# Packed expert numbers, sixty own rows and a ring of 24 rows in a routed feed-forward stage

**Profile.** How to read it: one execution, slowest core, us unless ns; L and a number is a source line. 1 busy time by engine, 2 the same in 40 slices (tenths; PEclk the granted TensorE clock), 3 DMA queues, 4 the chain that set the end, 5 groups by cost and what they waited for, 6 DMA issues and landing times.

```text
span 439.0 us, 6947 instructions
## 1 busy us (share of the span) xinstructions
PE 383.2 (87%) x1927; PEld 264.9 (60%) x1928; DVE 311.7 (71%) x829; ACT 223.8 (51%) x415; POOL 206.7 (47%) x229
## 2 busy tenths in 40 slices
PE   8999999999939989987665699899999978789983
PEld 7788888888829989955432344444444434345462
DVE  3399878887884879888667367765666666646993
ACT  2432645555432334865764367677667655557210
POOL 2002110211141006999677777726777777770700
PEclk9999999999968998996966599999999999999998
DMA  7400843341313067330865121109421111110058
GB/s 167 116 0 16 212 134 102 106 117 46 92 47 92 3 186 198 95 93 0 347 213 141 54 54 51 48 24 343 130 52 50 54 54 53 51 51 12 0 132 239
DMA packets 53016, 43.63 MB, mean 99 GB/s; under 512 B 20686, under 2 KB 45980, under 8 KB 52732
## 3 DMA queue, kind: packets, MB, share of 16 engines
q1 hardware_dynamic: 44276, 32.09, 25.0%
q0 software_dynamic: 4416, 9.05, 7.4%
q10 hardware_dynamic: 4296, 2.15, 1.8%
HBM read 34.86 MB, written 8.42 MB: 99 GB/s over the span
## 4 chain that ended last, share of the span: by engine, by line
PE 49%; issue 29%; DVE 11%; ACT 5%; POOL 3%; DVEq 1%; POOLq 0%; ACTq 0%
PE P L898 26%; PE P L834 6%; DVE BIG L1612 3%; PE P L872 3%; PE P L671 3%; DVE H L1728 2%; POOL rs L542 2%; PE P L1003 2%; PE P L663 2%; PE P L646 1%; PE P L680 1%; PE P L753 1%; ACT P L1210 1%; DVE arena L1586 1%; ACT arena L1202 1%
## 5 line engine op out<-in xcount | busy, mean ns | idle before, releaser
L898 PE MATMUL P<-w1T,arena 128*128 x276 | 130.7, 610 | 12.9 <-DVE BIG L1612 7.9
L1612 DVE TENSOR_TENSOR BIG<-BIG,P 128x512 f32 x138 | 94.9, 688 | 59.8 <-ACT P L1210 44.1
L1210 ACT ACTIVATE P<-P 128x512 f32<-128x512 f32 x138 | 80.3, 582 | 54.4 <-PE P L898 54.4
L586 POOL DMA_INDIRECT arena<-table,arena x90 | 85.8, 953 | 37.1 <-issue 26.8
L898 PEld LDWEIGHTS P<-w1T,arena 128*128 128x128 f32 x276 | 48.9, 193 | 62.7 <-issue 61.9
L542 POOL TENSOR_TENSOR rs<-ve,mhalf 123x4 f32<-123x4 f32 x16 | 17.9, 1117 | 107.9 <-DVE ve L1282 107.9
L586 POOL DMA_INDIRECT XN<-table,arena x48 | 47.9, 999 | 16.3 <-issue 14.3
L1044 ACT ACTIVATE arena<-P 128x492 f32<-128x492 f32 x48 | 27.8, 582 | 50.5 <-PE P L628 50.4
L628 PE MATMUL P<-xh,wh 128*128 128x498 f32 x144 | 42.5, 404 | 0.0
L628 PE MATMUL P<-xl,wh 128*128 128x498 f32 x144 | 40.6, 390 | 0.0
L628 PE MATMUL P<-xh,wl 128*128 128x498 f32 x144 | 40.5, 390 | 0.0
(11 more groups left out here) (235 smaller groups left out, 600.7 us busy)
## 6 DMA issues: line engine op xcount, KB each, us to landing
arena<-kpad SPq DMA_DIRECT2D x16, 492.0 KB, 4.1
XN<-in_L_ffn_w SPq DMA_DIRECT2D x1, 4096.0 KB, 16.6
arena<-in_x SPq DMA_DIRECT2D x16, 224.0 KB
table<-XN SPq DMA_DIRECT2D x4, 896.0 KB
BIG<-table SPq DMA_DIRECT2D x1, 2048.0 KB, 8.3
out<-H SPq DMA_DIRECT2D x8, 224.0 KB
out<-H ACTq DMA_DIRECT2D x8, 224.0 KB
arena<-table,arena POOLq DMA_INDIRECT x90, 2.5
```

Source lines behind the costliest of these rows:

```text
L586: pool.indirect_dma_start(out=row_of(n), out_offset=None, in_=table[0:(QA * QB + 1) * TROW, :] if n < NA else table[:, :], in_offset=bass. ...
L898: nc.tensor.matmul(bank[:, :], stat, w1T[:, bass.ds(e * FF, FF)], start=True, stop=True).then_inc(expert_mm, 1)
L1210: nc.scalar.activation(bank[:, :], bank[:, :], ACT.Silu).then_inc(silu_done, 1)
L1612: v.tensor_tensor(at, at, bank[:, :], ALU.add).then_inc(esum_step, 1)
```

**Old kernel.**

| what | value |
|---|---|
| time, median of 3 (range) | 440.49 us (439.39 to 440.69) |
| profiled execution: time, span | 440.74 us, 439.0 us |
| busy over the span: PE, DVE, ACT, POOL | 87%, 71%, 51%, 47% |
| gathers (L586) in `XN` x48, in the ring x90: mean of one | 999 ns, 953 ns |
| accumulations (L1612) x138: busy, mean of one | 94.9 us, 688 ns |
| silu (L1210) x138: busy, mean of one | 80.3 us, 582 ns |
| expert matmuls (L898) x276: busy | 130.7 us |
| start of one group of three tiles to the next, chain of waits, 283.95 to 307.19 us | 2.90 us |
| twelve tiles, chain of waits, 327.13 to 340.13 us; 24 tiles, 361.90 to 391.83 us | 13.0 us; 29.9 us |

**Computes.**

```python
h = _L0_tok_ref(x, kernel)                         # gated conv of width 3, recurrence over time
h = h + _L0_attn_ref(_layernorm(h), A, B, h0)      # long convolution, gelu
h = h + _L0_ffn_ref(_layernorm(h), gate, w1, w2)

def _L0_ffn_ref(hidden_states, gate_weight, w1, w2):   # E=16 experts, FF=512, D=128
    x = hidden_states.reshape(-1, D)                   # 64 * 123 tokens
    top_vals, top_idx = jax.lax.top_k(x @ gate_weight.T, 2)
    routing_w = jax.nn.softmax(top_vals, axis=-1)
    mask = jnp.any(top_idx[:, :, None] == jnp.arange(E)[None, None, :], axis=1)
    h = jax.nn.silu(jnp.einsum('td,efd->tef', x, w1))
    counts = jnp.sum(mask, axis=0)
    h_mean = jnp.einsum('tef,te->ef', h, mask.astype(h.dtype)) / jnp.maximum(counts, 1)[:, None]
    y_mean = jnp.where((counts > 0)[:, None], jnp.einsum('ef,edf->ed', h_mean, w2), 0.0)
    return jnp.einsum('tk,tkd->td', routing_w, y_mean[top_idx]).reshape(B, S, D)
```

**Change tried.** The first list is cut to a multiple of six tiles (NA = 42, NB = 96). The expert numbers of six tiles are multiplied with powers of 16 where the tile ends are compared, summed by one reduce into a word, and TensorE and VectorE load one word for six tiles and take the number out of it by shift and mask. The unrolled part grows from 48 to 60 tiles, each with a row of its own in `XN`. The loop has three passes of 24 tiles, and its ring has 24 rows, the 12 new ones in `BIG`.

```diff
--- before.py
+++ after.py
@@ -48,22 +48,25 @@
 NTOK = B * T
 
 NT = (2 * NTOK + E * (SLOT - 1)) // SLOT
-UNROLL = 12
+UNROLL = 24
 GG = 3
-GSLOTS = 4
+GSLOTS = 8
 GBUF = GG * GSLOTS
 QA = 2
-NA = -(-(2 * QA * QB * T - E * (SLOT - 1)) // SLOT)
+REGS = 6
+NA = -(-(2 * QA * QB * T - E * (SLOT - 1)) // SLOT) // REGS * REGS
 NB = NT - NA
-UNROLLED = 4 * UNROLL
-REGS = 6
+UNROLLED = 60
 OUT_OF_LIST = 999.0
 OB = 8
 OG = 4
 ON_ACT = 16
 PER_Q = ON_ACT // OG
 BITS = 8
-assert NT % GG == 0 and UNROLL % GBUF == 0 and NT <= 256 and NA <= UNROLLED
+PASSES = (NT - REGS - UNROLLED) // UNROLL
+assert NT % GG == 0 and UNROLL == GBUF and NT <= 256 and NA <= UNROLLED <= B
+assert UNROLLED + PASSES * UNROLL == NT - REGS and UNROLLED % REGS == 0 and UNROLL % (2 * REGS) == 0
+assert E <= 16 and 16 ** REGS <= 2 ** 24 and NT % REGS == 0
 
 
 def groups():
@@ -180,7 +183,7 @@
         gl = carve(2, CG, B)
         x2T = carve(2, 4, T)
         GTs = x2T.rearrange("p k b t -> p (k b t)")[:, 0:2 * GG * SLOT].rearrange("p (k n) -> p k n", k=2)
-        G = carve(GBUF - NCHUNK, D)
+        G = carve(4, D)
         st2 = carve(B, 6)
         mm2 = carve(3, B)
         ve2 = carve(B)
@@ -203,7 +206,7 @@
         HBx = carve(2 * NCHUNK * NB, dt=BF16)
         HBA = HBx[:, 0:4 * QA * NA].rearrange("p (k c n) -> p k c n", k=2, c=2 * QA)
         HBB = HBx.rearrange("p (k c n) -> p k c n", k=2, c=NCHUNK)
-        rows = [G[:, n] for n in range(GBUF - NCHUNK)] + [arena[:, at + n * D:at + (n + 1) * D] for n in range(NCHUNK)]
+        rows = [G[:, n] for n in range(4)] + [arena[:, at + n * D:at + (n + 1) * D] for n in range(NCHUNK)]
         cntP = carve(NCHUNK, dt=BF16)
         Ri = carve(2, NCHUNK, dt=I32)
         Rlo = carve(NCHUNK)
@@ -214,7 +217,9 @@
         tiles_f = carve(2)
         begin, taken, left = carve(1), carve(1), carve(1)
         tend = carve(1)
-        eid = carve(NT, dt=I32)
+        eidf = carve(NT // REGS)
+        eid = carve(NT // REGS, dt=I32)
+        pow16 = carve(NB)
         small = carve(2, E)
         y = carve(E)
         yrep = carve(HB, E)
@@ -227,6 +232,7 @@
         mask = BIG[:, at:at + B * E // 2].bitcast(BF16).rearrange("p (q n) -> p q n", q=NQ)
         at += B * E // 2
         ohl.append(BIG[:, at:at + QB * 128].bitcast(BF16).rearrange("p (n s) -> p n s", s=128))
+        rows += [BIG[:, at + n * D:at + (n + 1) * D] for n in range(GBUF - len(rows))]
 
         RTh, RTl = (a[:, :, 0:4 * T].rearrange("p h (g t) -> p h g t", g=4) for a in (xh, xl))
         yh, yl = (a[:].rearrange("p w n -> p (w n)")[:, 0:HB * D].rearrange("p (b d) -> p b d", b=HB) for a in (wh, wl))
@@ -577,6 +583,9 @@
             norms(0)
             for i in range(7):
                 pool.memset(powers[:, i:i + 1], 2 ** i)
+
+            for k in range(REGS):
+                pool.memset(pow16.rearrange("p (n k) -> p n k", k=REGS)[:, :, k], 16.0 ** k)
             pool.memset(powers[:, 7:8], 2 ** 24).then_inc(pool_const, 1)
             norms(1)
             norms(2)
@@ -881,14 +890,15 @@
                 g_transposes(g, (gathered[slot], 16 * sum(GROUPS[i][1] for i in users)),
                              [row_of(n) for n in range(first, first + count)])
 
-            regs = [[pe.alloc_register(f"pe_expert{k}_{j}") for j in range(REGS)] for k in range(2)]
-
-            def load_experts(block, at):
-
-                pe.load(regs[block % 2], eid[0:1, bass.ds(at, REGS)])
+            words = [pe.alloc_register(f"pe_experts{k}") for k in range(2)]
+
+            def load_experts(parity, block):
+
+                pe.load(words[parity], eid[0:1, bass.ds(block, 1)])
 
             def expert(n, bank, stat, k):
-                e = pe.snap(regs[k // REGS % 2][k % REGS], min_val=0, max_val=E - 1)
+                word = pe.snap(words[k // REGS % 2], min_val=0, max_val=16 ** REGS - 1)
+                e = (word >> (4 * (k % REGS))) & 15
                 if not isinstance(n, int) or n >= len(XP):
                     pe.wait_ge(esum_step, n - 5)
                 elif n == 4:
@@ -903,7 +913,7 @@
                 if n % REGS == 0 and n + REGS < NT:
                     if n + 2 * REGS > NA:
                         pe.wait_ge(eid_ready, 2)
-                    load_experts(n // REGS + 1, n + REGS)
+                    load_experts((n // REGS + 1) % 2, n // REGS + 1)
                 g = next(i for i, (first, count) in enumerate(GROUPS) if first <= n < first + count)
                 pe.wait_ge(GT_ready, g + 1)
                 j = n - GROUPS[g][0]
@@ -974,24 +984,25 @@
                         mm = nc.tensor.transpose(PRT[:, k * T:(k + 1) * T],
                                                  L[0:T, b:b + HB].rearrange("p b e -> p (b e)"), ident[0:T, 0:T])
                     mm.then_inc(RT_mm, 1)
-            with pe.Fori(UNROLLED // UNROLL, NT // UNROLL) as i:
-                for j in range(UNROLL // GG):
-                    g = i * (UNROLL // GG) + j
+            with pe.Fori(0, PASSES) as i:
+                for j in range(GSLOTS):
+                    n = i * UNROLL + (UNROLLED + j * GG)
+                    g = i * GSLOTS + (EARLY_GROUPS + j)
                     slot = (j + 1) % GSLOTS
-                    nth = i - UNROLLED // UNROLL + (j + 1) // GSLOTS
-                    g_transposes(g + 1, (gathered[slot], 16 * GG * (nth + 2)), rows[slot * GG:(slot + 1) * GG])
+
+                    g_transposes(g + 1, (gathered[slot], (i + (j + 1) // GSLOTS) * (16 * GG) + 32 * GG),
+                                 rows[slot * GG:(slot + 1) * GG])
                     if j * GG % REGS == 0:
-                        load_experts(j * GG // REGS + 1, i * UNROLL + (j * GG + REGS))
+                        load_experts((j * GG // REGS + 1) % 2, i * (UNROLL // REGS) + ((UNROLLED + j * GG) // REGS + 1))
                     pe.wait_ge(GT_ready, g + 1)
                     for k in range(GG):
-                        expert(i * UNROLL + j * GG + k, XP[(j * GG + k) % len(XP)],
-                               GTs[:, j % 2, k * SLOT:(k + 1) * SLOT], j * GG + k)
-            for n in range(NT // UNROLL * UNROLL, NT):
+                        at = j * GG + k
+                        expert(n + k, XP[at % len(XP)], GTs[:, (EARLY_GROUPS + j) % 2, k * SLOT:(k + 1) * SLOT], at)
+            for n in range(NT - REGS, NT):
                 g = next(i for i, (first, count) in enumerate(GROUPS) if first <= n < first + count)
                 if n == GROUPS[g][0]:
                     transposes_of(g + 1)
                 expert_of(n)
-
 
 
             keep_warm(PT, 8)
@@ -1236,13 +1247,14 @@
                     h = RT_AT.index(n)
                     act.wait_ge(RT_mm, h + 1)
                     nc.scalar.copy(xh[:, h, 0:4 * T], PRT[:, 0:4 * T]).then_inc(RT_high, 1)
-            with act.Fori(UNROLLED // UNROLL, NT // UNROLL) as i:
-                for j in range(UNROLL // GG):
-                    g = i * (UNROLL // GG) + j
-                    copy_GT(g + 1, (j + 1) % 2, i * UNROLL + j * GG)
+            with act.Fori(0, PASSES) as i:
+                for j in range(GSLOTS):
+                    n = i * UNROLL + (UNROLLED + j * GG)
+                    g = i * GSLOTS + (EARLY_GROUPS + j)
+                    copy_GT(g + 1, (EARLY_GROUPS + j + 1) % 2, n)
                     for k in range(GG):
-                        silu(i * UNROLL + j * GG + k, XP[(j * GG + k) % len(XP)])
-            for n in range(NT // UNROLL * UNROLL, NT):
+                        silu(n + k, XP[(j * GG + k) % len(XP)])
+            for n in range(NT - REGS, NT):
                 g = next(i for i, (first, count) in enumerate(GROUPS) if first <= n < first + count)
                 if n == GROUPS[g][0]:
                     copy_of(g + 1)
@@ -1556,6 +1568,11 @@
                     step(v.tensor_copy(tiles_f[:, 1:2], tiles_i[:, 1:2]))
                     v.tensor_tensor(tilesb[:, 1:2], tiles_f[:, 1:2], taken[:], ALU.subtract).then_inc(tiles_ready, 1)
 
+            def tile_ends(n):
+
+                v.scalar_tensor_tensor(out=ends[:, 0:n], in0=iotb[0:E - 1, 0:n], scalar=tend[0:E - 1, 0:1],
+                                       in1=pow16[0:E - 1, 0:n], op0=ALU.is_ge, op1=ALU.mult).then_inc(ends_ready, 1)
+
             def first_list():
 
                 dve.wait_ge(tile_base_mm, 1)
@@ -1564,14 +1581,14 @@
                 step(v.tensor_scalar(left[:], base_at, -1.0, float(NA), ALU.mult, ALU.add))
                 step(v.tensor_scalar(taken[:], left[:], 0.0, tiles_f[:, 0:1], ALU.max, ALU.min))
                 step(v.tensor_tensor(tend[:], begin[:], taken[:], ALU.add))
-                v.tensor_scalar(ends[:, 0:NA], iotb[0:E - 1, 0:NA], tend[0:E - 1, 0:1], None, ALU.is_ge).then_inc(ends_ready, 1)
+                tile_ends(NA)
 
             def second_list():
                 dve.wait_ge(tile_base_mm, 2)
                 dve.wait_ge(tiles_ready, 2)
                 v.tensor_tensor(begin[:], base_at, taken[:], ALU.subtract)
```

(33 more changed lines are left out.)

**After the run.** Change in run time: -2.1%.

The changed kernel took 431.40 us (median of nine executions) against 440.06 us (ten), a ratio of 0.9792 with a 95% interval of 0.9774 to 0.9810. One of the nine was slow, 645.56 us at a granted clock of 0.555, and the ratio leaves it out: the ten fast executions of the changed kernel on record, profiled ones among them, have a median of 430.94 us. The spans of the two profiled executions are 429.0 and 439.0 us.

What follows compares the result with a forecast made beforehand. The prediction took the expert stage to be paced by VectorE up to about 350 us, then by GpSimd's gathers; -10.0 us for the gather wait and +0.5 us for reduces and fills gave -9.5 us, so 431 us, range 427.5 to 436.5.

Steps and rivals of the forecast that it cites:

- a sum of 9.5 us saved: Expert stage: 10.0 us saved by the gather wait, less 0.5 us for the reduces and the fills on GpSimd.
- The wait of GpSimd goes wholly: GpSimd's 9.95 us stop before gather 61 vanishes, gather 85 does not wait, and the last gather starts at 385 us.
- the 313: Predicted time, about 313 us, at which TensorE transposes tile 60, before GpSimd reaches gather 85 at about 319 us.
- TensorE and VectorE must then be 10 us faster: Expert stage: if the gathers still set the end, both engines must finish 10 us sooner.
- One load for six tiles leaves 0.4 of the 0.95 us: VectorE's accumulations: a block of six pays 0.4 instead of 0.95 us over the plain gap, as an estimate.
- The 7 to 8 us so forecast: Register loads: 0.5 us less for each of 13 blocks plus half the loop edges, 7 to 8 us.
- late gather waits: Expert stage: said to cover the rest of the 10 us beyond the 7 to 8 us from the loads; no size given.
- The last sum trails the last gather by 9.3 us: End of the expert stage: this distance stays about so if the gathers still set the end.
- The allowance of 0.5 us: Cost set against the saving: the reduce in front of each list, 0.3 us, and the fills on GpSimd; 0.5 us in the sum.
- The way to 445 us: Slower case: shift, mask and product show in the queues, 24 us in VectorE's pace, about 445 us; chance of slower 0.06.
- the 14: Slower case: 14 us of gather limit now hidden, taken off the 24 us along with the loads saved.

**Why the prediction was right.**

The forecast was 431 us, by a sum of 9.5 us saved; 431.40 was measured, 8.7 us less than before (9.1 by the median of 430.94 us on which the ratio rests). The two profiled spans differ by 10.0 us: 9.9 at the last gather and 0.4 in what follows up to the last sum, less 0.3 behind it. Why the medians differ by less than the two profiled executions is not shown. The main cause: the last part of the expert stage runs at the pace of GpSimd's gathers, 1.249 us each, and before the change GpSimd stood still for 9.95 us ahead of the 61st of 138 gathers, because its ring of twelve rows waited for TensorE. Now it issues all 138 with gaps of at most 0.31 us, the last gather starts at 385.02 us instead of 394.89, and the last expert sum at 393.9 instead of 404.2. A further 2.94 us of work put on GpSimd in the changed kernel made it 3.4 us slower, so the gathers set its end.

- **The wait of GpSimd goes wholly, 10 us.** Right: 9.87 us at the last gather. The premise, that TensorE has transposed tile 60 before gather 85 wants its row, held with more room than said: TensorE did so at about 308 us, not 313, and gather 85 came at 318.9. No row gave the 313: the kernel before transposed tile 60 at 309.9 us already, and the change brought that forward by some 2 us.
- **TensorE and VectorE must then be 10 us faster too.** Right, and it is why neither half of the change gives the whole. With the rows and the ring alone the kernel took 436.23 us: the gathers ended early, but the loads of six registers on VectorE's queue kept six tiles at 6.3 to 6.8 us in the loop and the last sum came 13.2 us behind the last gather, against 8.9. The further operation on GpSimd cost that kernel nothing (435.98 us). With the packed word alone it took 436.84 us: GpSimd still stopped for 6.91 us. The halves give 3.8 and 3.2 us, together 7.0, and the whole change 8.7 by the medians; the step from either half to the whole is about 5 us.
- **One load for six tiles leaves 0.4 of the 0.95 us that the old loads cost in a block of six.** Too cautious a size. The load fell from 1.404 to 0.306 us on VectorE's queue, and before the loop no trace of it is left: its groups of three come every 2.90 us, TensorE's pace. It did not move the sum, since TensorE and then the gathers bind first. The 7 to 8 us so forecast sufficed: VectorE's end had to move by 6 us, from 399.8 us with the rows and the ring alone to 393.9. The "late gather waits" that were to cover the rest of the 10 us had no number and were not needed. The changed kernel also works the address out ahead of both waits and swaps the waits; no run separates this from the load.
- **The last sum trails the last gather by 9.3 us, as before.** It is 8.9 us. The allowance of 0.5 us for the reduce ahead of each list and the fills on GpSimd was not seen: the reduce takes 0.19 and 0.24 us, but the first gather starts at 210.65 us after 210.71, and the first expert sum at 250.2 after 251.0. The prediction did not count that TensorE's load is shorter there too: in the kernel before, and with the rows and the ring alone, the first expert matmuls started 0.8 us after TensorE's transposes, in the changed kernel right behind them. That the load is the cause is inferred from its place in the queue.
- **The way to 445 us, by three more register operations for each tile in VectorE's pace,** did not come. Its own terms, 24 us more, 7 to 8 less for the loads and 14 less for the gathers, give 442 to 443 us and not 445, and no row shows the 14. On VectorE's queue shift, mask and product are there, with medians of 45, 110 and 77 ns for a tile beside the 46 ns of the address, but they stand ahead of the waits and run while the accumulation before, 0.69 us, is still under way. The gap between two accumulations is 0.17 us before the loop and 0.22 in it, after 0.21 and 0.22.

What the larger ring is worth beside the 60 own rows stays open: with a ring of 12 rows in place of 24 the kernel took 433.41 us, 2.0 us more, within what the intervals allow to be nothing, while its profiled execution showed a stop of 4.91 us and the end 4.6 us later.

**What to carry to other kernels.**

Where a stage shows two paces in a row, work out when each engine would be done if the other were free, and lift both limits at once: here each fix alone gave 3 to 4 us and both gave 9. Look for an engine's single long stop far ahead of the stretch where it sets the pace; here the 9.95 us lost there came back as 9.87 at the last gather. A small extra operation, once at the stop and once behind it, tells slack from path: 2.94 us cost nothing beyond the noise at the stop (440.66 us against 440.19), and 3.4 us in the stretch without a stop of the changed kernel. A chain of waits can name a releaser that only happened to end then; compare the gap with those of its neighbours. A register load belongs on the list of costs when it stands in the queue of an engine with steady work, and register arithmetic that stands ahead of the waits was free here, under instructions of 0.69 us.

**What the runs showed of the hardware.**

A load of six registers from SBUF took 1.404 us on VectorE's queue and 1.469 on TensorE's, a load of one 0.306 and 0.303. From these two sizes each further register costs, as an estimate, 0.22 us on VectorE's queue (1.098 over five) and 0.23 on TensorE's (1.166 over five). Four register instructions for a tile, 278 ns by their medians, added nothing to a queue whose engine works 690 ns on each tile.

A gather of 128 rows held GpSimd for 0.94 us with 0.30 us until the next, by the medians of all three buffers that it wrote, and landed 2.5 us after its start; six of the changed kernel's gathers, all of them among the 60 into `XN`, took 1.2 to 1.9 us. The Trainium skill, Perfetto Trace Analysis, in the section "DMA Instruction — SWDGE (GPSIMD)", says that such an instruction's end in the profile is the end of descriptor generation, not of the data movement; the trace agrees: the gather that started at 377.52 us ended as an instruction 0.94 us later, at 378.46, and its data landed at 380.11, 2.59 us after the start.
